# Position innermost in the split query and key tiles of an attention kernel

## What was changed

The free axis of `qs`, `ks` and of the split parts, 16 heads by 128 positions by 4 sequences, is laid out as (head, sequence, position) and no longer as (head, position, sequence). The splitting steps then read their bank and write their part in the same order. A position product picks its 64 moving columns one position apart per sequence, 128 elements (256 bytes) from one to the next; before, they were 16 runs of four neighbours. A content product reads 128 neighbouring elements on both sides; before, every fourth element.

```diff
-        qs4 = qs[:, :].rearrange("p (h l b) -> p h l b", l=S, b=GB)
-        ks4 = [k[:, :].rearrange("p (h l b) -> p h l b", l=S, b=GB) for k in ks]
+        qs4 = qs[:, :].rearrange("p (h b l) -> p h b l", l=S, b=GB)
+        ks4 = [k[:, :].rearrange("p (h b l) -> p h b l", l=S, b=GB) for k in ks]
...
         def part(use, k, e):
-            return parts3(use)[:, k, e * TOK:(e + 1) * TOK].rearrange("p (l b) -> p l b", b=GB)
-
-        def product(bank):
-            return ps[bank][:, :].rearrange("p (b l) -> p l b", b=GB)
+            return parts3(use)[:, k, e * TOK:(e + 1) * TOK]
+
+        def product(use, bank):
+            return ps[bank][:, :]
...
# relq
-                    ins = mm(ps[bank][:, i * HB:(i + 1) * HB], eqw[0:KR1, S - 1 - m:TW - m], ks4[g % 2][0:KR1, :, m, :],
+                    ins = mm(ps[bank][:, i * HB:(i + 1) * HB], eqw[0:KR1, S - 1 - m:TW - m], ks4[g % 2][0:KR1, :, :, m],
                              start=True, stop=True)
...
# relk
-                    ins = mm(ps[bank][:, i * HB:(i + 1) * HB], ekw[0:KR, S - 1 - l:TW - l], qs4[0:KR, :, l, :],
+                    ins = mm(ps[bank][:, i * HB:(i + 1) * HB], ekw[0:KR, S - 1 - l:TW - l], qs4[0:KR, :, :, l],
                              start=True, stop=True)
...
# logits
-                    mm(columns[b], qs4[0:KR, u, :, b], ks4[g % 2][0:KR, u, :, b], start=b == 0, stop=False,
+                    mm(columns[b], qs4[0:KR, u, b, :], ks4[g % 2][0:KR, u, b, :], start=b == 0, stop=False,
                        skip_group_check=True)
```

More of the change, by code:

```diff
@@ L600, in first_part @@
                 act.wait_ge(full[bank], n + 1)
-                copy(part(use, 0, e), product(bank)).then_inc(part0[use], 1)
+                copy(part(use, 0, e), product(use, bank)).then_inc(part0[use], 1)
             def second_part(g, e, use):
                 act.wait_ge(left_in[use], CT * g + e + 1)
-                copy(part(use, 1, e), product(bank_of(use, g, e))).then_inc(part1[use], 1)
+                copy(part(use, 1, e), product(use, bank_of(use, g, e))).then_inc(part1[use], 1)
             def v_out(g, i):
@@ L801, in left_over @@
                 dve.wait_ge(part0[use], CT * g + e + 1)
-                tile = product(bank_of(use, g, e))
+                tile = product(use, bank_of(use, g, e))
                 vec.tensor_tensor(tile, tile, part(use, 0, e), ALU.subtract).then_inc(left_in[use], 1)
@@ L807, in last_part @@
                 bank = bank_of(use, g, e)
-                vec.tensor_tensor(part(use, 2, e), product(bank), part(use, 1, e), ALU.subtract).then_inc(empty[bank], 1)
+                vec.tensor_tensor(part(use, 2, e), product(use, bank), part(use, 1, e), ALU.subtract).then_inc(empty[bank], 1)
             def relq(g, c):
```

## What the kernel has to compute

```
q, k, v = proj(Wq), proj(Wk), proj(Wv)           # b h l d
a_q, a_k, a_v = Eq[rel], Ek[rel], Ev[rel]        # rel = clip(l - m, -64, 64) + 64
content = einsum('bhld,bhmd->bhlm', q, k)
rel_k   = einsum('bhld,lmd->bhlm', q, a_k)
rel_q   = einsum('bhmd,lmd->bhlm', k, a_q)
pos_pos = einsum('lmd,lmd->lm', a_q, a_k)
attn = softmax((content + rel_k + rel_q + pos_pos) * scale)
out  = einsum('bhlm,bhmd->bhld', attn, v) + einsum('bhlm,lmd->bhld', attn, a_v)
```

## The kernel as it stood

| | before |
|---|---|
| time, median of 3 runs | 345.44 us (345.2 to 346.88) |
| profiled execution, its own time | 346.73 us |
| span of its slowest core | 344.9 us (cores 333.7 to 344.9) |
| granted TensorE clock, that core | 0.923 of full speed |
| TensorE busy, matmul / weight load | 81% / 69% |
| VectorE / ScalarE / GpSimd busy | 65% / 48% / 37% |

### One profiled run, no edit

The page is one execution under the profiler, slowest core; times in us unless marked ns, Lnnn a source line. Parts: engine busy times, 40 slices in busy tenths (PEclk is TensorE's granted clock), DMA queues, the critical chain, the costliest instruction groups (busy, mean ns, idle before and its releaser), DMA issues.

```text
span 344.9 us, 9660 instructions; the slowest of 8 cores (333.7 to 344.9 us)
## 1 busy us (share of the span) xinstructions
PE 280.4 (81%) x3810; PEld 236.6 (69%) x3810; DVE 225.9 (65%) x880; ACT 166.4 (48%) x306; POOL 127.5 (37%) x132
## 2 busy tenths in 40 slices
PE   0486425799993998799999897999999999975494
PEld 0362325777983895488988875798889899874383
DVE  5956925576760486998849649788027997642853
ACT  5025214534563493246666751556648356833241
POOL 5124110048771503586368027354000687200200
PEclk9998856699997899899999998999999999999587
DMA  5642889006597140324952320369424100033012
GB/s 144 172 151 90 165 174 176 9 2 165 130 183 141 46 124 21 106 81 118 224 86 74 124 55 2 91 186 200 77 70 146 36 2 4 2 97 88 2 41 81
DMA packets 25290, 33.47 MB, mean 97 GB/s; under 512 B 10811, under 2 KB 20667, under 8 KB 23582
## 3 DMA queue, kind: packets, MB, share of 16 engines
q1 hardware_dynamic: 24478, 30.77, 36.4%
q0 software_dynamic: 768, 2.10, 2.6%
HBM read 20.28 MB, written 12.58 MB: 95 GB/s over the span
## 4 chain that ended last, share of the span: by engine, by line
PE 51%; DMA 23%; DVE 9%; issue 8%; SPq 3%; ACT 3%; POOL 2%; DVEq 0%; POOLq 0%; ACTq 0%
PE ps L951 17%; DMA o_dram<-split 9%; PE ps L972 7%; PE ps L965 7%; PE ps L1063 7%; PE ps L1090 4%; PE ps L1114 3%; DMA idty<-in_ids 3%; PE ps L1050 3%; DMA q_dram<-split 3%; DMA qs<-q_dram 2%; DVE rq L834 2%; PE ps L1037 2%; DMA orel<-o_dram 2%; SPq L410 2%
## 5 line engine op out<-in xcount | busy, mean ns | idle before, releaser
L539 POOL TENSOR_TENSOR rq<-rq,mx 128x512 f32<-128x512 f32 x64 | 66.3, 1051 | 61.2 <-DVE mx L834 60.9
L834 DVE CUSTOM_DVE_ANT_0 rq<-ps,rq 128x128 f32<-128x128 f32 x256 | 57.6, 283 | 6.4 <-PE ps L951 6.3
L634 ACT ACTIVATE rk<-ps 128x512 f32<-128x512 f32 x64 | 40.8, 648 | 33.9 <-PE ps L951 33.7
L556 ACT ACTIVATE split<-ps 128x512 bf16<-128x512 f32 (+1 forms) x48 | 28.0, 593 | 39.5 <-DVE ps L803 19.0
L1063 PE MATMUL ps<-ks,qs 96*128 96x128 bf16 x256 | 40.8, 294 | 7.1 <-DVE mx L834 6.2
L951 PE MATMUL ps<-ident,rk 128*128 128x128 f32 x256 | 40.1, 279 | 0.0
L511 POOL TENSOR_TENSOR rstd<-veps,neghalf 128x2 f32<-128x2 f32 x24 | 18.2, 760 | 57.2 <-DVE veps L772 57.2
L1063 PEld LDWEIGHTS ps<-ks,qs 96*128 96x128 bf16 x256 | 27.1, 116 | 17.6 <-issue 8.9
L951 PE MATMUL ps<-ident,rq 128*128 128x128 f32 x256 | 38.9, 277 | 0.3 <-ACT rk L634 0.3
L556 ACT ACTIVATE rq<-ps 128x512 f32<-128x512 f32 x47 | 25.2, 601 | 28.7 <-PE ps L1037 28.7
L1037 PE MATMUL ps<-ks,eqw 99*128 99x64 bf16 x512 | 22.1, 206 | 17.2 <-DMA ks<-k_dram 11.3
(11 more groups left out here) (99 smaller groups left out, 507.4 us busy)
## 6 DMA issues: line engine op xcount, KB each, us to landing
o_dram<-split SPq DMA_DIRECT2D x16, 256.0 KB
k_dram<-split SPq DMA_DIRECT2D x8, 384.0 KB, 4.1
ks<-k_dram SPq DMA_DIRECT2D x8, 384.0 KB, 5.5
q_dram<-split SPq DMA_DIRECT2D x8, 384.0 KB, 4.2
qs<-q_dram SPq DMA_DIRECT2D x8, 384.0 KB, 6.6
ks<-k_dram SPq DMA_DIRECT2D x8, 256.0 KB, 7.1
qs<-q_dram SPq DMA_DIRECT2D x8, 256.0 KB, 8.4
orel<-o_dram SPq DMA_DIRECT2D x16, 128.0 KB, 4.4
```

Source lines behind the costliest of these rows:

```text
L539: gps.tensor_tensor(part_, part_, mx[:, GB * u:GB * (u + 1)].unsqueeze(2).broadcast_to([P, GB, S]), ALU.subtract).then_inc(centred, 1)
L556: return nc.scalar.activation(dst, src, ACT.Copy)
L634: nc.scalar.activation(pt5[:, u].rearrange("p x b y -> p b x y"), ps[bank][:, :].rearrange("p (b x y) -> p b x y", b=GB, y=2), ACT.Exp, sc ...
L834: ins = vec.tensor_tensor_reduce(out=rq3[:, n, :], in0=ps[bank][:, b * S:(b + 1) * S], in1=rq3[:, n, :], scale=1.0, scalar=LOWEST, op0=ALU ...
```

## Forecast, written ahead of the run

The prediction worked on the chain of waits through TensorE's reads: position products +13 us, content products -5, a sum of +8, less 1 for position products hidden behind evictions of their banks. It forecast 352 us, 338 to 367.

## Measured

Run time went up by 17.6%.

The changed kernel takes 406.83 us (median of 10 runs, 406.05 to 416.02), against 346.51 us before (10 runs): a ratio of 1.1756, 95% interval 1.1725 to 1.1787. In the run of 416.02 us four cores had a lower clock (0.76 where the others had 0.82), and the ratio, one of means, leaves it out. The change makes the kernel some 60 us slower.

What follows compares the result with a forecast made beforehand.

Steps and rivals of the forecast that it cites:

- what gains and what loses: Splitting, bytes, transfers and instruction counts stay; content products give back 12.5 us of TensorE time, position products cost 25 us more.
- the price of a far column: Position products: columns 256 bytes apart at 0.88 ns each, so 56 ns a product, 24 ns more, in all 25 us.
- scaling the chain's share: Position products' 16.5 us on the chain of waits, scaled by 56/31.6, grows by 13 us.
- the content gain: Content products, 112 to 63 ns: their 24 us on the chain shrinks by 10.5 us, counted as 5 for VectorE's maximum.
- strongest way to the other side: Content products slow through strided weight load alone, moving columns at one rate: only the gain stays, 339 us; faster given 27%.

## Review

### Why the direction was right and the size far off

**The main cause.** The kernel became slower, 406.83 us against 346.51, because each of its 1,024 position products now reads 64 moving columns that lie 256 bytes apart. One takes 111 ns, where runs of four neighbours took 31.6. With the new layout kept everywhere, and only the position products made to read 64 neighbouring elements (not their position's), the kernel took 337.12 us, a ratio of 0.9789 to the kernel before, where the change has 1.1756. The step of that read, with the lower clock that comes with it, is thus worth 0.197 of 344.8 us, 68 us; all else in the change gains about 7. The forecast was 352 us, 338 to 367.

**Right: what gains and what loses.** The prediction said that splitting, transfers and instruction counts would give nothing, that content products would become cheaper and position products dearer, and that the second would win. All four hold. VectorE's splitting pass has a median of 698 ns (696 before), and the run with neighbouring columns shows no loss left in the layout.

**Wrong: the price of a far column.** The prediction took the price of a far column from the content products of before, which read every fourth element. The step that failed is "At the content price per column, 112/128 = 0.88 ns, one takes 56 ns, 24 ns more, in all 25 us". The content products of before read their columns in 8-byte steps, two to a 16-byte piece of memory; the new position products touch a new piece with every column. Priced by column, a read with two columns to a piece stood in for one with a single column to a piece. In a sweep of steps, 64 columns took 61 ns at 8 bytes and 112 to 118 ns at 16, 32, 254 and 256 bytes: about 1.8 ns for every 16-byte piece touched, where 32 pieces are touched in the first case and 64 in the others. So one product costs 79 ns more, not 24, and all 1,024 cost 81 us more, not 25, by the full-clock price of before.

The Trainium skill (SBUF — State Buffer, "Door 1: The DMA port swizzle") tells of 16-byte lines and of a penalty for each access that crosses to a new one, and the sweep agrees with the size of the line. It also says that two hits in a line are enough for full bandwidth. At the full clock they were not: 61 ns with two columns per line, 31 to 35 ns with four or more. At half clock they nearly were, 60.6 ns against 53.1 for neighbours (1.94 and 1.70 us for 32). At the full clock, then, the measured rows bear out the penalty for each new line and not the free second hit. The prediction cited the page and then left it out of its sum.

**Wrong: scaling the chain's share.** The prediction scaled the 16.5 us that position products held on the chain of waits. Even with the right price that gives 16.5 x (111/31.6 - 1) = 41 us, and the measured cost is 68. More than half of the position products' time was off that chain, in the shadow of transfers; made 79 ns longer they outgrew the shadow and came onto it. They rose from 5% to 28% of the chain, and the write of the position-weighted values fell from 9% to 3%. The TensorE time added (76 us: 116.9 us busy against 40.6) was the better guide. What it hid behind was small: TensorE had waited 7.3 us in the position stages (each from a group's first position product to its first content product), most of it for the query slots of the first group, whose stage grew by 10 us where the others grew by 22.

**Missing: the clock.** The sum had no term for it. While TensorE works at the far step's pace its granted clock falls to 1.2 GHz. The products themselves don't care (110 ns at full clock, 111 at half), but the next ones do: the eight value-projection products behind the query products went from 1.97 to 3.69 us. With the keys' layout changed alone, query products that still read runs of four took 6.67 us per 128 at a granted clock of 0.52, against 4.04 us at full clock before; that kernel took 370.11 us, 8 us more than expected with 1 us allowed for this in each of three groups. Over the four position stages of the changed kernel, the products that it leaves alone take 9.3 us more than before. That is put down to the lower clock; it stands beside 75.9 us more for the position products themselves, and 7.3 us of TensorE's waits went away.

**Nearly right: the content gain.** The forecast was that 12.5 us of TensorE time would be given back and 5 us of it arrive, the rest lost in waiting for VectorE's maximum. The content products went from 112 to 57 ns, 14 us of TensorE time. With the position products made to read neighbours, 7 us arrived, and TensorE's waits for the maximum rose from 6.2 to 10.1 us. In the changed kernel itself these waits fell to 0.9 us, and the logits stages (each from a group's first content product to its last) became 17.6 us shorter in all. Part of that is another gain, which the prediction did not count: in the two middle groups VectorE now adds the position-weighted values of the group ahead (4.4 us a group) during the longer position stage, where before it waited for their transfer and added them ahead of the maximum. The forecast left open whether the moving columns or the weights had made them slow. With queries alone changed (contiguous weights, stepped columns) four products took 0.45 us, as before; with keys alone changed (stepped weights, contiguous columns) 0.22 us. The columns did it, so the forecast's strongest way to the other side, a gain because only the weights' step counts, was closed.

The halves agree with this cause: the new layout for the queries alone cost 10.6%, for the keys alone 7.4%, and the sum, 18.0%, is near the change's 17.6%. They do not prove it by themselves, since their position stages and logits stages add up less well than their totals. Why the clock falls at the far step's pace stays open; no run changed the clock alone.

### What to carry to other kernels

Price a stepped read of moving columns by the 16-byte pieces it touches, not by its columns: in these runs, at the full clock, four bfloat16 values per piece or more cost little or nothing, two cost double, and one costs nearly four times as much, from 16 to 256 bytes of step. Where two products want opposite orders of one tile, compare the pieces of each times its count, and a layout that gives each of them part of its wish (here four neighbours for one, 8-byte steps for the other) can beat one that gives a single product all. Weights in 8-byte steps cost nothing that shows (0.22 against 0.23 us for four products), so at such a step the side to be stepped is best the weight side; wider steps of the weights were not tried.

### What the runs showed that was not expected

- The price of a stepped read was the same at both clocks: 32 products in 8-byte steps took 1.94 us at 1.2 GHz and 1.95 us at 2.4 GHz.
- Weights read in 8-byte steps did not delay the content products: 0.22 us for four, the same within 0.01 us as with contiguous weights.
- A TensorE stage that reads slowly leaves a lower clock to the cheap stage behind it: the same 128 query products took 4.04 us at a granted clock of 1.00 before, and 6.67 us at 0.52 behind slow key products.
- A longer stage can shorten the next: with only the queries changed, the logits stages of the middle groups became 5.2 and 4.6 us shorter with content products as slow as before, as 4.4 us of VectorE work and its wait for a transfer moved out of each.
